# Bias features of an attention layer: four chunks of tokens in four groups of 32 partitions, first products between the norms

**Profiler page.** One profiled execution on the slowest core, in us unless ns is written; L12 is line 12 of the kernel. 1 busy time (PEld: TensorE's weight loads), 2 busy tenths in 40 slices (PEclk: granted clock), 3 DMA queues, 4 the chain that ended last, 5 costly groups with the idle time before them and its releaser, 6 DMA issues.

```text
span 3767.7 us, 66449 instructions
## 1 busy us (share of the span) xinstructions
PE 3593.2 (95%) x24697; PEld 2099.3 (56%) x24697; DVE 2840.2 (75%) x5643; ACT 2347.5 (62%) x4045; POOL 472.3 (13%) x518
## 2 busy tenths in 40 slices
PE   5999999999999977999999997899999999999999
PEld 3555555555555544565566554355555555555655
DVE  6777878878787766777777777577777877878785
ACT  4666666666666635666666653566666666666664
POOL 2000000000000012323322321000000000001000
PEclk9999999999999988999999997899999999999999
DMA  1000000000000000000000000000000000000000
GB/s 49 8 9 11 10 9 10 9 8 13 7 8 10 13 8 3 16 16 13 16 11 16 14 13 6 20 8 9 8 13 7 10 12 8 9 8 11 7 10 15
DMA packets 43641, 43.14 MB, mean 11 GB/s; under 512 B 16210, under 2 KB 30298, under 8 KB 43066
## 3 DMA queue, kind: packets, MB, share of 16 engines
q1 hardware_dynamic: 43322, 38.88, 3.5%
HBM read 36.38 MB, written 1.69 MB: 10 GB/s over the span
## 4 chain that ended last, share of the span: by engine, by line
PE 87%; DVE 6%; ACT 2%; issue 2%; SPq 1%; POOL 1%; DMA 1%; DVEq 0%; POOLq 0%
PE ps L601 83%; DVE over L1416 1%; PE ps L888 1%; PE ps L949 1%; DVE wexp L1416 1%; PE ps L960 1%; SPq L516 1%; DMA auxQ<-mrow 1%; DVE V L1324 0%; DVE stats L1312 0%; DVE acc L1393 0%; PE ps L986 0%; ACT over L1121 0%; ACT wexp L1121 0%; SPq L472 0%
## 5 line engine op out<-in xcount | busy, mean ns | idle before, releaser
L1393 DVE TENSOR_TENSOR acc<-acc,work 128x1024 f32<-128x1024 f32 (+2 forms) x1152 | 1384.0, 1201 | 62.8 <-ACT work L1106 18.5
L601 PE MATMUL ps<-work,V 128*64 128x512 f32 (+3 forms) x5376 | 1232.9, 579 | 0.0
L601 PE MATMUL ps<-Qh,Kh 64*128 64x512 f32 (+3 forms) x2688 | 864.6, 482 | 22.8 <-DMA auxQ<-mrow 9.6
L1103 ACT ACTIVATE work<-ps 128x512 f32<-128x512 f32 (+1 forms) x1344 | 791.5, 589 | 90.0 <-PE ps L601 85.7
L1416 DVE CUSTOM_DVE_ANT_0 over<-ps,over,mpart 128x512 f32<-128x512 f32 (+3 forms) x642 | 423.3, 697 | 501.5 <-PE ps L601 493.4
L1106 ACT ACTIVATE work<-ps 128x512 f32<-128x512 f32 (+1 forms) x1344 | 797.8, 594 | 0.0
L601 PEld LDWEIGHTS ps<-work,V 128*64 128x64 f32 x5376 | 448.4, 137 | 542.0 <-issue 444.5
L601 PE MATMUL ps<-Qh,Kl 64*128 64x512 f32 (+3 forms) x2688 | 734.0, 387 | 0.0
L601 PE MATMUL ps<-Ql,Kh 64*128 64x512 f32 (+3 forms) x2688 | 728.8, 383 | 0.0
L601 PE MATMUL ps<-auxQ,auxK 64*128 64x512 bf16 (+3 forms) x2688 | 722.3, 380 | 0.0
L1088 ACT ACTIVATE over<-ps 128x1024 f32<-128x1024 f32 (+1 forms) x321 | 315.9, 984 | 575.5 <-PE ps L601 575.5
(11 more groups left out here) (197 smaller groups left out, 2921.9 us busy)
## 6 DMA issues: line engine op xcount, KB each, us to landing
rden<-inverse_sums SPq DMA_DIRECT2D x186, 128.0 KB, 2.9
auxQ<-mrow SPq DMA_DIRECT2D x384, 1.0 KB
wqk<-in_wqk SPq DMA_DIRECT2D x24, 128.0 KB, 2.5
dcomp<-rden SPq DMA_DIRECT2D x186, 2.0 KB
wv<-in_wv SPq DMA_DIRECT2D x24, 64.0 KB, 2.3
inverse_sums<-rcomp SPq DMA_DIRECT2D x93, 4.0 KB, 1.3
work<-in_mlp_w SPq DMA_DIRECT2D x1, 1024.0 KB
work<-in_c_aux SPq DMA_DIRECT2D x1, 1024.0 KB, 4.9
```

The source lines that it names most:

```text
L601: return pe.matmul(o, w, m, start=start, stop=stop, skip_group_check=True)
L1103: act.activation(work[:, 2 * e, q0:CH], ps[:, b, q0:CH], ACT.Exp, scale=L.scale)\
L1393: dve.tensor_tensor(o, o, work[:, slots[two]:slots[two] + 2, q0:CH], ALU.add).then_inc(s["acc_ready"], 1)
```

**Old kernel.**

| what | us |
|---|---|
| median of 3 runs | 3768.69 |
| lowest and highest run | 3767.81, 3769.44 |
| span of the profiled execution | 3767.7 |
| TensorE busy | 3593.2 (95%) |
| VectorE busy | 2840.2 (75%) |
| ScalarE busy | 2347.5 (62%) |
| GpSimd busy | 472.3 (13%) |

**Computes.**

```python
# DIM 128, HEADS 16, NUM_FEATURES 5, ext_w1 [5, 128, 64], ext_w2 [5, 64], faw [16, 5]
hmid = gelu(einsum('bnd,fdk->bfnk', x, ext_w1) + ext_b1[None, :, None, :], approximate=False)
feature_scores = sigmoid(einsum('bfnk,fk->bfn', hmid, ext_w2) + ext_b2[None, :, None]).transpose(0, 2, 1)
...
dots = einsum('bhid,bhjd->bhij', q, k) * scale
dots = where(mask[None, None, :, :], dots, neg)
fw = softmax(faw, axis=-1)
bias = einsum('bnf,hf->bhn', feature_scores, fw)[..., None]
attn = softmax(dots + bias, axis=-1)
...
```

**Change tried.** The first products of a chunk become `hidden_features`, called between the norms of the chunks. The weights of the second products get 32 columns for 5 (the rest zero), and the four chunks' products go to partitions 0, 32, 64 and 96 of one PSUM bank, ordered by part and not by chunk. One Sigmoid takes that bank, one head product with a block-placed `fawT` (128 x 64) gives the 64 rows of 16 heads x 4 chunks, one copy writes `brow`, VectorE splits it in two operations, and three stores replace eight. The transpose of the head weights moves into `mlp(0, 5)`, and its copy (now four) ahead of VectorE's residual sum of that layer.

```diff
+FQ = P // NC
...
-        w2b = sb("w2b", [P, 3, NF])
-        b2ext = sb("b2ext", [NF, 1])
+        w2b = sb("w2b", [P, 3, FQ])
+        b2ext = sb("b2ext", [P, 1])
         faw = sb("faw", [HEADS, 8])
-        fawT = sb("fawT", [NF, HEADS])
+        fawp = sb("fawp", [HEADS, NC, FQ])
+        fawT = sb("fawT", [P, HEADS, NC])
...
-        fs = [acc[0:NF, c // 2, c % 2, :] for c in range(NC)]
-        brow = [(over if c < 2 else oT)[0:HEADS, c % 2, :] for c in range(NC)]
-        bparts = [acc[0:HEADS, c // 2, c % 2, :].bitcast(BF16).rearrange("h (m q) -> h m q", m=2) for c in range(NC)]
+        fs = acc[:, 0, 0, :]
+        brow = over[0:HEADS * NC, 0, :]
+        bparts = acc[0:HEADS * NC, 1, 0, :].bitcast(BF16).rearrange("h (m q) -> h m q", m=2)
...
# sync engine, bias_rows
-                for c in range(NC):
-                    sp.wait_ge(br_ready, c + 1)
-                    sp.dma_start(brow_dram[:, c * CH:(c + 1) * CH], brow[c]).then_inc(br_out, 16)
-                    sp.wait_ge(bp_ready, 2 * c + 2)
-                    sp.dma_start(bparts_dram[:, :, c * CH:(c + 1) * CH], bparts[c]).then_inc(br_out, 16)
-                sp.wait_ge(br_out, 32 * NC)
+                sp.wait_ge(br_ready, 1)
+                sp.dma_start(brow_dram.rearrange("h (c q) -> (h c) q", c=NC), brow).then_inc(br_out, 16)
+                for m in range(2):
+                    sp.wait_ge(bp_ready, m + 1)
+                    sp.dma_start(bparts_dram[m].rearrange("h (c q) -> (h c) q", c=NC), bparts[:, m, :]).then_inc(br_out, 16)
+                sp.wait_ge(br_out, 48)
...
# TensorE, in mlp
+                    if c == 1 and n == 0:
+                        pe.wait_ge(fw_ready, 1)
+                        pe.transpose(ps[:, 0, 0:HEADS], fawp[:].rearrange("h c f -> h (c f)"), ident[0:HEADS, 0:HEADS])\
+                            .then_inc(fwT_psum, 1)
...
# TensorE, features
-                pe.wait_ge(yt_ready, 7 * NC)
-                for c in range(NC):
-                    for m in range(3):
-                        M = P if m < 2 else FH
-                        at_least(pe, ft_ready, 3 * c + m - 5)
-                        pe.matmul(ps[0:M, (3 * c + m) % 6, :], wext[:, m * P:m * P + M], yv[:, c * CH:(c + 1) * CH],
-                                  start=True, stop=True).then_inc(ft_psum, 1)
-                pe.wait_ge(fw_ready, 1)
-                pe.transpose(ps[0:NF, 7, 0:HEADS], faw[:, 0:NF], ident[0:HEADS, 0:HEADS]).then_inc(fwT_psum, 1)
                 pe.wait_ge(fw_ready, 2)
-                for c in range(NC):
-                    pe.wait_ge(ft_ready, 3 * c + 3)
-                    for m in range(3):
-                        M = P if m < 2 else FH
-                        mm = pe.matmul(ps[0:NF, (6 + c) % 8, :], w2b[0:M, m, :], fh[c][m][0:M, :], start=(m == 0), stop=(m == 2))
-                    mm.then_inc(fo_psum, 1)
-                for c in range(NC):
-                    pe.wait_ge(fs_ready, c + 1)
-                    pe.matmul(ps[0:HEADS, 4 + c, :], fawT[:], fs[c], start=True, stop=True).then_inc(br_psum, 1)
+                norm(6, 0)
+                norm(6, 1)
+                hidden_features(0, (0, 1))
+                norm(6, 2)
+                hidden_features(0, (2,))
+                norm(6, 3)
+                for c in range(1, NC):
+                    hidden_features(c, (0, 1, 2))
+                pe.wait_ge(ft_ready, 5)
+                for m in range(3):
+                    M = P if m < 2 else FH
+                    for c in range(NC):
+                        pe.wait_ge(ft_ready, 3 * c + m + 1)
+                        mm = pe.matmul(ps[c * FQ:(c + 1) * FQ, 0, :], w2b[0:M, m, :], fh[c][m][0:M, :],
+                                       start=(m == 0), stop=(m == 2), skip_group_check=True)
+                mm.then_inc(fo_psum, 1)
+                pe.wait_ge(fs_ready, 1)
+                pe.matmul(ps[0:HEADS * NC, 7, :], fawT[:].rearrange("p h c -> p (h c)"), fs, start=True, stop=True)\
+                    .then_inc(br_psum, 1)
+
+            def hidden_features(c, parts):
+
+                pe.wait_ge(yt_ready, 6 * NC + c + 1)
+                for m in parts:
+                    if (4 + 3 * c + m) % 8 == NC - 1:
+                        pe.wait_ge(yt_ready, 7 * NC)
+                    M = P if m < 2 else FH
+                    at_least(pe, ft_ready, 3 * c + m - 7)
+                    pe.matmul(ps[0:M, (4 + 3 * c + m) % 8, :], wext[:, m * P:m * P + M], yv[:, c * CH:(c + 1) * CH],
+                              start=True, stop=True).then_inc(ft_psum, 1)
...
# ScalarE
-            for c in range(NC):
-                act.wait_ge(fo_psum, c + 1)
-                act.activation(fs[c], ps[0:NF, (6 + c) % 8, :], ACT.Sigmoid, bias=b2ext[:]).then_inc(fs_ready, 1)
-            for c in range(NC):
-                act.wait_ge(br_psum, c + 1)
-                act.activation(brow[c], ps[0:HEADS, 4 + c, :], ACT.Copy, scale=1.0 / LAYERS[2].scale).then_inc(br_ready, 1)
+            act.wait_ge(fo_psum, 1)
+            act.activation(fs, bank(0), ACT.Sigmoid, bias=b2ext[:]).then_inc(fs_ready, 1)
+            act.wait_ge(br_psum, 1)
+            act.activation(brow, ps[0:HEADS * NC, 7, :], ACT.Copy, scale=1.0 / LAYERS[2].scale).then_inc(br_ready, 1)
...
# VectorE
             def features():
-                dve.wait_ge(fwT_psum, 1)
-                dve.tensor_copy(fawT[:], ps[0:NF, 7, 0:HEADS]).then_inc(fw_ready, 1)
                 auxiliary_rows()
-                for c in range(NC):
-                    dve.wait_ge(br_ready, c + 1)
-                    dve.tensor_copy(bparts[c][:, 0, :], brow[c]).then_inc(bp_ready, 1)
-                    dve.wait_ge(bp_ready, 2 * c + 1)
-                    dve.tensor_tensor(bparts[c][:, 1, :], brow[c], bparts[c][:, 0, :], ALU.subtract).then_inc(bp_ready, 1)
+                dve.wait_ge(br_ready, 1)
+                dve.tensor_copy(bparts[:, 0, :], brow).then_inc(bp_ready, 1)
+                dve.wait_ge(bp_ready, 1)
+                dve.tensor_tensor(bparts[:, 1, :], brow, bparts[:, 0, :], ALU.subtract).then_inc(bp_ready, 1)
+
+            def feature_weights():
+                dve.wait_ge(fwT_psum, 1)
+                for c in range(NC):
+                    ins = dve.tensor_copy(fawT[c * FQ:(c + 1) * FQ, :, c], ps[c * FQ:(c + 1) * FQ, 0, 0:HEADS])
+                ins.then_inc(fw_ready, 1)
...
             add_out(lo_psum, 4, 2, after=5)
+            feature_weights()
             add_out(F[0]["f_psum"], 4, 3, after=6)
             features()
```

More of the change, by code:

```diff
@@ L332, in program @@
         w2ext = sb("w2ext", [P, 3])
-        w2m = sb("w2m", [P, 3, NF])
-        w2b = sb("w2b", [P, 3, NF])
-        b2ext = sb("b2ext", [NF, 1])
+        w2m = sb("w2m", [P, 3, FQ])
+        w2b = sb("w2b", [P, 3, FQ])
+        b2ext = sb("b2ext", [P, 1])
         faw = sb("faw", [HEADS, 8])
-        fawT = sb("fawT", [NF, HEADS])
+        fawp = sb("fawp", [HEADS, NC, FQ])
+        fawT = sb("fawT", [P, HEADS, NC])
         brow_dram = nc.dram_tensor("bias_rows", [HEADS, T], F32, kind="Internal").ap()
-        bparts_dram = nc.dram_tensor("bias_parts", [HEADS, 2, T], BF16, kind="Internal").ap()
+        bparts_dram = nc.dram_tensor("bias_parts", [2, HEADS, T], BF16, kind="Internal").ap()
         rden_dram = nc.dram_tensor("inverse_sums", [2, CH], F32, kind="Internal").ap()
@@ L461, in program @@
             (wext[:], a["L3_wext"]), (bext[:], a["L3_bext"]), (w2ext[:], a["L3_w2ext"]), (w2m[:], a["c_w2m"]),
-            (b2ext[:], column(a["L3_attn_ext_b2"])), (faw[:, 0:NF], a["L3_attn_faw"]),
+            (b2ext[:], a["L3_b2ext"]), (faw[:, 0:NF], a["L3_attn_faw"]),
         ] + [(obias[:, n, :], rows(a[k])) for n, k in enumerate(
@@ L506, in load_bias @@
                         sp.dma_start(auxQ[p][h2 * DH + ROW_B:h2 * DH + ROW_B + 2, :],
-                                     bparts_dram[bass.ds(2 * h + h2, 1), :, :].rearrange("o m t -> (o m) t"))\
+                                     bparts_dram[:, bass.ds(2 * h + h2, 1), :].rearrange("m o t -> (m o) t"))\
                             .then_inc(s["bias_in"], 16)
@@ L1015, in _ @@
             mlp(0, 5)
-            for chunk in range(NC):
-                norm(6, chunk)
             features()
@@ L1180, in _ @@
                     act.wait_ge(ft_psum, 3 * c + m + 1)
-                    act.activation(fh[c][m][0:M, :], ps[0:M, (3 * c + m) % 6, :], ACT.Gelu, bias=bext[0:M, m:m + 1])\
+                    act.activation(fh[c][m][0:M, :], ps[0:M, (4 + 3 * c + m) % 8, :], ACT.Gelu, bias=bext[0:M, m:m + 1])\
                         .then_inc(ft_ready, 1)
-            for c in range(NC):
-                act.wait_ge(fo_psum, c + 1)
-                act.activation(fs[c], ps[0:NF, (6 + c) % 8, :], ACT.Sigmoid, bias=b2ext[:]).then_inc(fs_ready, 1)
-            for c in range(NC):
-                act.wait_ge(br_psum, c + 1)
-                act.activation(brow[c], ps[0:HEADS, 4 + c, :], ACT.Copy, scale=1.0 / LAYERS[2].scale).then_inc(br_ready, 1)
```

(28 more changed lines are left out.)

**Forecast.** The prediction took TensorE as on the chain almost without a gap between the last norm and the third attention's projections. Projections at 2391 instead of 2404.6 save 13.6 us, less 0.2: net 13.4, giving 3755.3 us, range 3749.5 to 3760.5.

**After the run.** About level: a run takes 0.42% less time than it did.

| kernel | median us | lowest, highest | runs |
|---|---|---|---|
| before, beside the changed one | 3767.86 | 3765.05, 3769.44 | 5 |
| changed | 3752.40 | 3751.62, 3754.45 | 5 |

The ratio is 0.9958 (95% interval 0.9947 to 0.9969): 15.5 us less. The profiled execution of the changed kernel took 3751.62 us, with a span of 3749.9 us, 17.8 us under the span before. Part of that difference is no work of the change: ahead of the first changed instruction ScalarE's instructions already stand 1.4 us earlier in this trace than in the one before. The added transpose and its copies in the feed-forward layer take 0.4 us of this back, so the stage starts 0.97 us earlier.

The account below looks back on a forecast made before the run.

Parts of the forecast that it names:

- twelve Gelus of 0.685 us behind a table load set the pace, the last one done at 2386: ScalarE behind the last norm: 1.28 us table load and 12 x 0.685 us, about 9.5 us with gaps, ending at 2386.
- the second products fall to half, 5.5 us, mostly issued under the Gelus, and end 3 us behind the last one: TensorE before the third attention: 24 passes in different column groups cost about 5.5 us, not 11.12, ending near 2389.
- one Sigmoid, one head product and gaps, 2.0 us: Behind the second products: Sigmoid 0.7 us, head product 1.0 instead of 3.98, gaps 0.4; projections start at about 2391.
- slipping first products between the norms: TensorE around the last norms: some six of 24 first-product passes slip into the gaps, delaying the last copy some 0.5 us.
- the transfers come at the same distance as before, so nothing is given back: Behind the head product: the transfers come at the same distance as before the change.
- the added transpose and the small copies cost 0.2 us: The added transpose and four small copies cost 0.2 us, taken off the 13.6 us gain.
- The way to the other side: TensorE stays at lower clock, groups don't overlap: 50 passes of 0.87 us, projections at 2414, 3778 us; slower given 0.03.

**Why the prediction was right, and which of its terms were off.**

The measured time, 3752.4 us, is 15.5 us below before; the prediction was 3755.3 us, 13.4 us below, with a range of 3749.5 to 3760.5. It was counted from a median of 3768.69 us, and before measured 3767.86 us beside the changed kernel, so 0.8 us of the 2.9 us between forecast and result is the base.

**The main cause.** Between the last norm and the attention TensorE was on the chain almost without a gap, so passes removed there were removed from the time. The largest part is the concurrency of the four column groups in the second products (those that reduce the hidden rows of a chunk to 5): 24 passes took 11.12 us before and 2.89 us after. With these products merely reordered, so that neighbours write the same group of 32 columns, they took 11.24 us again and the kernel 3761.1 us instead of 3752.4, more than half of the gain. Undone one by one, the parts make the projections start 8.3 us later (grouping), 5.6 us (first products slipped between the norms) and 2.6 us (one head product for four): 16.5 of the 17.4 us by which they were ahead. In the attention's main loop 9.1, 4.0 and 2.1 us of these are left, of 17.1.

The forecast had the projections start at 2391; they started 3.8 us earlier, at 2387.2 on the clock of the kernel before. Of this 1.9 us came from the Gelus, 0.8 from the second products behind them and 1.1 from the Sigmoid and the head product. The next three steps take these in turn.

**Step: twelve Gelus of 0.685 us behind a table load set the pace, the last one done at 2386.** The pace was ScalarE's: from the table load on it was idle once, for 0.23 us. But the last Gelu ended at 2383.1, which is 2384.1 on the clock of the kernel before. About 0.9 us is that the duration of one instruction was taken for its distance to the next; eleven in one piece took 6.42 us, 0.58 us each. The norm's last copy was delayed by 0.2 us and not by 0.5. The rest, some 0.7 us, was an allowance for passes at the lower clock, and none ran at it. The table load cost its own 1.28 us: it began 0.02 us behind the norm's last copy and the first Gelu followed it at once. The Trainium skill, "ScalarE: Activation LUTs", section "What ACT_TABLE_LOAD costs", has about 1283 ns for the load, as here, and about 2.66 us for a switch with its drain. The second figure does not hold here: from the end of the copy to the start of the first Gelu it was 1.31 us.

**Step: the second products fall to half, 5.5 us, mostly issued under the Gelus, and end 3 us behind the last one.** Two misses cancelled here, which is luck. The price was the term mis-sized: it was read from projections that use two column groups and carried over to four. The records show four passes, one for each group, starting within 0.02 us, and the next four 0.43 us later: the cost is that of a quarter, 0.12 us a pass, and not of a half. The overlap was wrong the other way: none of the 24 passes was issued before the last first product, which stands ahead of them in TensorE's queue; they started at 2382.35, 0.8 us before the last Gelu ended. So they ended 2.2 us behind it where 3 were forecast. The Trainium skill, "TensorEngine Tiling (Array Packing)", section "Theoretical Speedup", gives up to 4x for a small dimension of at most 32; the trace agrees, with 11.24 / 2.89 = 3.9. The run that reordered them adds that the order in the queue decides: the same products in the same groups, chunk by chunk, gained nothing.

**Step: one Sigmoid, one head product and gaps, 2.0 us.** From the end of the second products to the first projection it was 0.9 us. The projection needs no result of the head product, and one half of it writes the other 64 columns, so its first pass starts 0.11 us behind the head product's and the two run together. Repeating the head product four times cost 2.6 us at the projections and 2.5 us at the first mask product.

**Step: slipping first products between the norms.** Right in kind: six passes slipped in, as forecast. The forecast named two reasons, work that runs in TensorE's gaps and passes that run at the lower clock, and counted on a part of the stretch staying at half clock. It did not: the granted clock was 1.00 from 2366 to 2391 where it had been 0.50 for 6.8 us. With all norms put first again the half-clock stretch came back and the 24 passes took 13.70 us. In the kernel before, useless products at the same places kept the clock up and brought the passes from 13.85 to 11.74 us. So of the 5.6 us about 2.1 are the clock, and the other 3.5 work taken out from behind the norms; the first is measured in the kernel before, the second is the remainder and was not measured by itself.

**Step: the transfers come at the same distance as before, so nothing is given back.** From the end of the head products to the issue of the last load of bias rows it was 5.5 us before and 4.8 us after, so they came a little sooner than forecast. But the step left out the projections. At full clock the five ahead of the first mask product take about 5 us instead of 7.4, less than the 6.4 us of copy, split, store and load of the bias rows, and TensorE waits 2.11 us for `auxQ`. The projections' start was 17.4 us ahead and the end of the fifth 19.5, of which 18.3 are left behind that wait, and 17.1 in the main loop. That little was given back against the projections' start is the sum of a gain and a loss that the forecast had neither of. This wait is where the chain now runs, and it is why the clock's gain in the projections did not reach the end. With useless products between the norms of the kernel before it was the same: 5.3 us ahead at the fifth projection, 3.0 behind the wait.

**Step: the added transpose and the small copies cost 0.2 us.** They cost about 0.4 us: in each of the four traces with them the instructions fall back by that much against the kernel before inside the feed-forward layer, and in the trace of the kernel before with useless products, which lacks them, by 0.06 us.

**What the errors came to.** The projections started 3.8 us further ahead than forecast, and the medians came out 2.1 us further apart. Of the difference 0.3 us was given back by the main loop and 0.2 us went into the transpose. The rest, over 1 us, is what separates two single traces from the medians; single runs of before spread from 3763.7 to 3770.5 us over 21 runs. The way to the other side, a clock kept low by the waits and groups that do not overlap, did not show in either part.

**What to carry to other kernels.**

Thin products (few output columns) of independent chunks should go to different column groups and stand next to each other in the queue, ordered by what they accumulate over and not by chunk; the order alone was worth 8.7 us of 3761. A stretch in which TensorE only transposed and waited was paid twice here, in the gap and in the half clock behind it, so independent products are worth trying there. Once such a chain is short, look at what ran beside it: here the store and the load of the bias rows took over as the last to arrive, and they are what is left to shorten.

**What the runs showed of the hardware.**

- Four column groups of a 128 x 32 product run at the same time even where each product has two passes: groups of four passes at a distance of 0.43 us, 3.9 times the rate of the serial order.
- Useless work made the kernel faster: six passes put between the norms of the kernel before kept the granted clock at 1.00 where it had been 0.50, in the first products and in the projections (a half-clock stretch came later, from 2410.3 for 3.4 us), and the time fell from 3767.6 to 3763.8 us (ratio 0.9980 to 0.9999).
- In the kernel before, the granted clock fell to 0.50 at 2372.9 us, in a stretch in which TensorE had only 16 transposes of 128 columns and idle times of 1.96 and 0.69 us, and stayed there for 6.8 us, over the start of the first products. What in it lowers the clock was not taken apart.
